# Picked attention rows, whole second tiles and paired score banks in a vision-transformer block

### What is the reference?

```python
def attention(x, Wq, bq, Wk, bk, Wv, bv):             # the first one has its weights per head
    q, k, v = heads(x, Wq, bq), heads(x, Wk, bk), heads(x, Wv, bv)
    w = softmax(einsum('bhsd,bhtd->bhst', q, k) / sqrt(16))
    return einsum('bhst,bhtd->bshd', w, v)

tokens = concat([cls, patches @ W_map + b_map]) + positions      # 128 x 197 x 192, K = 768
x = (tokens - mean_of_image) / sqrt(var_of_image + eps) * ln_w + ln_b
h = tokens + attention(x, ...)
h = h + attention(layernorm(h), ...) @ w_proj + b_proj
f = (relu(layernorm(h) @ W1.T + b1) @ W2.T + b2) @ Wo.T + bo
out = h + layernorm(f) * gamma + beta
```

### What does the change do?

The four rows of a quad's output are no longer transposed with the identity but multiplied by a matrix that picks 68 of the 128 columns: 16 columns of each of 4 heads, and one column of each with its sum. Matmuls, copies and additions that took the second tile with 69 rows take it with 128 rows; the buffers have padding for that, and two instructions on the two tiles become one. The scores have two pairs of adjacent banks, one for each tile, and one exponential reads a pair (788 columns). The mean and variance of an image are summed in free columns of a maxima bank instead of a bank of the table. The table of jobs and the order within a quad are changed to suit, and the second image's `down` product moves from step 1 to step 6.

```diff
-JOBS = [("down_0", "c3", 0), ("down_1", "c3", 1), ("ot1_0", "c1", 0), ("ot1_1", "c1", 1),
+JOBS = [("down_0", "c3", 0), ("down_1", "c3", 0), ("ot1_0", "c1", 0), ("ot1_1", "c1", 1),
         ("mt2", "c2", 2), ("ot1_2", "c1", 0),
-        ("emb_0", "e", 3), ("emb_1", "e", 4), ("xt2_0", "c1", 2), ("xt2_1", "c1", 1),
-        ("g2_0", "c1", 0), ("g2_1", "c1", 1), ("g2_2", "c1", 0), ("mean", "e", 1), ("var", "e", 1),
+        ("emb_0", "e", 3), ("emb_1", "e", 4), ("xt2_0", "c1", 1), ("xt2_1", "c1", 2),
+        ("g2_0", "c1", 0), ("g2_1", "c1", 3), ("g2_2", "c1", 0),
         ("ot2_0", "c2", 0), ("ot2_1", "c2", 1), ("mt1", "a", 2), ("ot2_2", "c2", 0),
-        ("v1_0", "a", 3), ("v1_1", "a", 4), ("xt1_0", "e", 2), ("xt1_1", "e", 1),
-        ("at_0", "c2", 3), ("at_1", "c2", 4), ("g1_0", "e", 0), ("proj_0", "c2", 2), ("proj_1", "c2", 3),
-        ("g1_1", "e", 1), ("g1_2", "e", 4), ("v2_0", "c1", 0), ("v2_1", "c1", 2),
-        ("ft_0", "c2", 3), ("ft_1", "c2", 4), ("up", "c2", 1)]
-ORDER = ["scores", "maxima", "scores", "maxima", "scores", "scores", "maxima", "values"]
+        ("v1_0", "a", 3), ("v1_1", "a", 4), ("xt1_0", "e", 1), ("xt1_1", "e", 2),
+        ("at_0", "c2", 3), ("at_1", "c2", 4), ("g1_0", "e", 0), ("proj_0", "c2", 1), ("proj_1", "c2", 2),
+        ("g1_1", "e", 3), ("g1_2", "e", 4), ("v2_0", "c1", 0), ("v2_1", "c1", 1),
+        ("ft_0", "c2", 2), ("ft_1", "c2", 3), ("up", "c2", 0)]
+ORDER = ["scores", "scores", "maxima", "scores", "scores", "maxima", "values", "maxima"]
...
-RING = [2, 3, 4]
-assert STEPS % len(RING) == 0
+PAIRS = [(1, 2), (3, 4)]
+MEAN, VAR = 400, 408
+MEAN_STEP, VAR_STEP = 8, 14
...
-        work = [bank(f"work{k}") for k in range(NBANK)]
-        sc_bank = [work[k] for k in RING]
+        sc_bank = [ctx.enter_context(nc.psum_tensor(f"sc_bank{k}", [P, 2, 512], F32)) for k in range(2)]
+        work = [bank("work0")] + [sc_bank[k][:, half, :] for k in range(2) for half in range(2)]
...
-                nc.scalar.copy(down[0:ROWS[0], 2 * b, :], work[k][0:ROWS[0], 0:D])
-                nc.scalar.copy(down[0:ROWS[1], 2 * b + 1, :],
-                               work[k][0:ROWS[1], D:2 * D]).then_inc(read[k], 1)
+                nc.scalar.copy(down[:, 2 * b:2 * b + 2, :].rearrange("p t d -> p (t d)"),
+                               work[k][:, 0:2 * D]).then_inc(read[k], 1)
...
+                    if q in (3, 5):
+                        evacuate_values((q - 3) // IMGS)
                     if above(QUADS * number + q - 1):
 
                         act.wait_ge(av_full, QUADS * number + q - 1)
-                    for j in range(4):
-                        hp, T = j // 2, j % 2
-                        step = 4 * q + j
-                        act.wait_ge(sc_full, STEPS * number + step + 1)
+                    for T, R in enumerate(ROWS):
+                        act.wait_ge(sc_full, STEPS * number + 4 * q + 2 * T + 2)
                         nc.scalar.activation(
-                            probs[0:ROWS[T], q % 2, T, 2 * hp:2 * hp + 2, :],
-                            sc_bank[step % len(RING)][0:ROWS[T], 0:2 * S].rearrange("p (h s) -> p h s", h=2),
+                            probs[0:R, q % 2, T, :, :].rearrange("p (k h) s -> p k h s", k=2),
+                            sc_bank[T][0:R, :, 0:2 * S].rearrange("p k (h s) -> p k h s", h=2),
                             ACT.Exp, scale=float(DH) ** -0.5).then_inc(exp_done, 1)
-                        if j == 0 and q in (3, 5):
-                            evacuate_values((q - 3) // IMGS)
-                        between(step)
+                        between(2 * q + T)
...
-                    for T in range(2):
-                        R = ROWS[T]
-                        last = nc.scalar.copy(
-                            val[s][0:R, 2 * b + T, :, 0:DH],
-                            work[k][0:R, T * D:(T + 1) * D].rearrange("p (h d) -> p h d", h=HEADS))
-                    last.then_inc(read[k], 1)
+                    nc.scalar.copy(
+                        val[s][:, 2 * b:2 * b + 2, :, 0:DH].rearrange("p t h d -> p (t h) d"),
+                        work[k][:, 0:2 * D].rearrange("p (h d) -> p h d", d=DH)).then_inc(read[k], 1)
...
+                if step == MEAN_STEP:
+                    dve.wait_ge(mean_full, i + 3)
+                    nc.vector.tensor_reduce(mean_img[:], mx_bank[0][:, MEAN:MEAN + 2 * IMGS].rearrange("p (t b) -> p b t", t=2),
+                                            AX.X, ALU.add).then_inc(mean_read, 1)
+                    dve.wait_ge(mean_read, i + 3)
+                    for T, R in enumerate(ROWS):
+                        nc.vector.tensor_tensor(dev_img[0:R, T, :], mv_img[0:R, T, :, 0], mean_img[0:R, :],
+                                                ALU.subtract).then_inc(dev_done, 1)
+
+                if step == MEAN_STEP + 1:
+                    dve.wait_ge(dev_done, 2 * (i + 3))
                     nc.vector.tensor_tensor(sq_img[:], dev_img[:], dev_img[:], ALU.mult).then_inc(sq_done, 1)
-                if step == 10:
+                if step == MEAN_STEP + 2:
                     dve.wait_ge(sq_done, i + 3)
                     nc.vector.tensor_tensor(e_img[:], sq_img[:], mv_img[:, :, :, 1],
                                             ALU.add).then_inc(e_done, 1)
-                if step == 15:
-                    k, count = B.job("var")
-                    dve.wait_ge(full[k], count)
-                    nc.vector.tensor_scalar(var_img[:], work[k][:, 0:IMGS], LN_EPS, None,
-                                            ALU.add).then_inc(read[k], 1)
+                if step == VAR_STEP:
+                    dve.wait_ge(var_full, i + 3)
+                    nc.vector.tensor_reduce(var_sum[:], mx_bank[0][:, VAR:VAR + 2 * IMGS].rearrange("p (t b) -> p b t", t=2),
+                                            AX.X, ALU.add).then_inc(var_read, 1)
+                    dve.wait_ge(var_read, i + 3)
+                    nc.vector.tensor_scalar(var_img[:], var_sum[:], LN_EPS, None, ALU.add).then_inc(varimg_done, 1)
...
-                for T in range(2):
-                    R = ROWS[T]
-                    last = nc.vector.tensor_tensor(dst[0:R, 2 * b + T, :], work[k][0:R, T * D:(T + 1) * D],
-                                                   other(2 * b + T, T, R), ALU.add)
-                last.then_inc(read[k], 1)
+                nc.vector.tensor_tensor(dst[:, 2 * b:2 * b + 2, :],
+                                        work[k][:, 0:2 * D].rearrange("p (t d) -> p t d", t=2),
+                                        other, ALU.add).then_inc(read[k], 1)
...
             def scores_of(scores, step):
 
                 s, u, number, rings = scores
-                b, h0, T = step_of(step)
+                q, j = divmod(step, 4)
+                four, b = divmod(q, IMGS)
+                T, half = divmod(j, 2)
                 if step == 0:
                     pe.wait_ge(mrows_in[s], 16 * (u + 1))
-                if step < len(RING) and above(rings[step]):
-                    pe.wait_ge(read[RING[step]], rings[step])
-                if above(STEPS * number + step + 1 - len(RING)):
-                    pe.wait_ge(exp_done, STEPS * number + step + 1 - len(RING))
+                if q == 0 and half == 0:
+                    for k, count in rings(T):
+                        if above(count):
+                            pe.wait_ge(read[k], count)
+                pairs = 2 * QUADS * number + 2 * q + T
+                if half == 0 and above(pairs - 1):
+                    pe.wait_ge(exp_done, pairs - 1)
                 for h in (0, 1):
+                    head = 4 * four + 2 * half + h
                     last = nc.tensor.matmul(
-                        sc_bank[step % len(RING)][0:ROWS[T], h * S:(h + 1) * S],
-                        part(stack_k[s], KM, h0 + h, b, COLS[T]),
-                        part(stack_q[s], KM, h0 + h, b, slice(0, S)), start=True, stop=True)
+                        sc_bank[T][0:ROWS[T], half, h * S:(h + 1) * S],
+                        part(stack_k[s], KM, head, b, COLS[T]),
+                        part(stack_q[s], KM, head, b, slice(0, S)), start=True, stop=True)
                 last.then_inc(sc_full, 1)
 
             def times_values(scores, q):
 
                 s, u, number, rings = scores
                 four, b = divmod(q, IMGS)
-                pe.wait_ge(exp_done, STEPS * number + 4 * (q + 1))
+                pe.wait_ge(exp_done, 2 * QUADS * number + 2 * (q + 1))
...
-                    last = nc.tensor.transpose(ps[0:R, n * P:(n + 1) * P], attT[:, four, b, COLS[T]], ident)
+                    last = nc.tensor.matmul(ps[0:R, n * PICK:(n + 1) * PICK], attT[:, four, b, COLS[T]], pick,
+                                            start=True, stop=True)
...
-                            last = nc.tensor.matmul(ps[0:ROWS[T], T * D:(T + 1) * D],
-                                                    xT_[half][:, b, COLS[T]], w[half],
```

(127 more changed lines are left out.)

23 lines of the change are left out of this document (6 added, 17 removed).

### What does the profiler show before the change?

One profiled execution on the slowest core, in us unless ns is written; L12 is line 12 of the kernel. 1 busy time (PEld: TensorE's weight loads), 2 busy tenths in 40 slices (PEclk: granted clock), 3 DMA queues, 4 the chain that ended last, 5 costly groups with the idle time before them and its releaser, 6 DMA issues.

```text
span 4160.2 us, 118697 instructions
## 1 busy us (share of the span) xinstructions
PE 3979.1 (96%) x37256; PEld 2933.9 (71%) x37256; DVE 2844.3 (68%) x8798; ACT 2490.4 (60%) x6081; POOL 2117.6 (51%) x2759
## 2 busy tenths in 40 slices
PE   6999999999999999999999999999999999999986
PEld 4677777777777777777777777777777777777763
DVE  3676676677676776776776776776766766766762
ACT  1466666666666566566566666666666666666654
POOL 3454554554554555555555555555555555555532
PEclk8999999999999999999999999999999999999997
DMA  3445445545545545545544544554554554454431
GB/s 100 85 78 90 84 74 90 86 72 90 88 71 89 83 79 87 81 82 85 82 83 82 83 85 79 83 87 79 81 89 80 79 88 83 77 89 84 75 53 27
DMA packets 384896, 337.45 MB, mean 81 GB/s; under 512 B 51792, under 2 KB 376528, under 8 KB 376528
## 3 DMA queue, kind: packets, MB, share of 16 engines
q1 hardware_dynamic: 384848, 336.83, 49.3%
HBM read 81.23 MB, written 19.37 MB: 24 GB/s over the span
## 4 chain that ended last, share of the span: by engine, by line
PE 70%; DVE 9%; ACT 9%; issue 7%; POOL 3%; SPq 1%; DVEq 0%; DMA 0%; ACTq 0%; POOLq 0%
PE work L1030 12%; PE av_bank L944 11%; PE work L929 9%; PE mx_bank L893 9%; PE work L988 8%; PE work L999 7%; PE work L955 5%; ACT probs L511 3%; PE work L975 3%; DVE maxes L653 3%; PE work L1132 2%; PE work L1010 2%; ACT xn L553 2%; POOL rstd L400 2%; DVE bst L709 1%
## 5 line engine op out<-in xcount | busy, mean ns | idle before, releaser
L653 DVE TENSOR_REDUCE maxes<-mx_bank 128x2 f32<-128x394 f32 (+1 forms) x3072 | 1635.6, 559 | 653.2 <-PE mx_bank L893 640.2
L511 ACT ACTIVATE probs<-work 128x394 f32<-128x394 f32 (+1 forms) x3072 | 1333.8, 499 | 436.7 <-PE work L929 427.2
L893 PE MATMUL mx_bank<-stack_k,stack_q 96*128 96x197 bf16 (+1 forms) x6144 | 1020.8, 253 | 48.3 <-DVE maxes L653 19.7
L929 PE MATMUL work<-stack_q,stack_k 99*128 99x197 bf16 (+1 forms) x6144 | 959.8, 252 | 24.9 <-ACT probs L511 19.4
L383 POOL TENSOR_TENSOR parts<-rest,ones 128x394 bf16<-128x394 f32 x384 | 323.5, 842 | 967.8 <-DVE rest L696 967.8
L893 PEld LDWEIGHTS mx_bank<-stack_k,stack_q 96*128 96x128 bf16 (+1 forms) x6144 | 545.0, 107 | 303.6 <-DVE maxes L653 162.1
L929 PEld LDWEIGHTS work<-stack_q,stack_k 99*128 99x128 bf16 (+1 forms) x6144 | 524.6, 105 | 273.7 <-ACT probs L511 183.6
L944 PE MATMUL av_bank<-probs,val 128*32 128x197 f32 x12288 | 660.9, 336 | 9.6 <-ACT probs L511 1.3
L1030 PE MATMUL work<-const,xin 128*128 128x192 f32 (+1 forms) x3072 | 543.8, 327 | 0.7 <-DVE down_b L643 0.7
L1030 PEld LDWEIGHTS work<-const,xin 128*128 128x128 f32 (+1 forms) x3072 | 455.7, 166 | 27.8 <-DVE down_b L643 1.2
L944 PEld LDWEIGHTS av_bank<-probs,val 128*32 128x32 f32 x12288 | 321.8, 109 | 201.9 <-ACT probs L511 70.4
(11 more groups left out here) (120 smaller groups left out, 5879.0 us busy)
## 6 DMA issues: line engine op xcount, KB each, us to landing
xin<-x_dram SPq DMA_DIRECT2D x64, 1182.0 KB, 5.2
stack_q<-parts SPq DMA_DIRECT2D x768, 98.5 KB, 3.6
stack_k<-parts SPq DMA_DIRECT2D x768, 98.5 KB, 5.0
stack_q<-parts SPq DMA_DIRECT2D x768, 49.2 KB, 4.4
stack_k<-parts SPq DMA_DIRECT2D x768, 49.2 KB, 2.4
out_dram<-res SPq DMA_DIRECT2D x64, 192.0 KB
out_dram<-res SPq DMA_DIRECT2D x64, 103.5 KB
const<-const_dram SPq DMA_DIRECT2D x1, 3683.0 KB, 11.7
```

Of the source, the lines that this page charges most:

```text
L511: nc.scalar.activation(probs[0:ROWS[T], q % 2, T, 2 * hp:2 * hp + 2, :], sc_bank[step % len(RING)][0:ROWS[T], 0:2 * S].rearrange("p (h s) ...
L653: nc.vector.tensor_reduce(maxes[0:ROWS[T], 2 * b + T, h:h + 2], mx_bank[step % 2][0:ROWS[T], 0:2 * S].rearrange("p (h s) -> p h s", h=2), ...
L893: last = nc.tensor.matmul(mx_bank[step % 2][0:ROWS[T], h * S:(h + 1) * S], part(stack_q[s], KS, h0 + h, b, COLS[T]), part(stack_k[s], KS, ...
L929: last = nc.tensor.matmul(sc_bank[step % len(RING)][0:ROWS[T], h * S:(h + 1) * S], part(stack_k[s], KM, h0 + h, b, COLS[T]), part(stack_q[ ...
```

### How fast was the old version?

| | |
|---|---|
| time, median of 3 runs | 4167.65 us (4166.68 to 4169.83) |
| the profiled execution | 4162.02 us, span 4160.2 us, granted TensorE clock 0.987 |
| TensorE matmuls busy | 3979.1 us (96%) |
| TensorE weight loads busy | 2933.9 us (71%) |
| VectorE busy | 2844.3 us (68%) |
| ScalarE busy | 2490.4 us (60%) |
| GpSimd busy | 2117.6 us (51%) |
| the chain that ended last | TensorE 70%, VectorE 9%, ScalarE 9%, issue 7%, GpSimd 3% |

### What happened to the run time?

The edit cost 1.2% of the run time.

The changed kernel takes 4215.32 us (median, 4214.8 to 4219.65) against 4167.16 us before on the same chip: a ratio of 1.0117, 95% interval 1.0099 to 1.0134. It is slower by 48 us, where 150 us less were forecast.

A forecast was written before the change was run, and what follows sets the result against it. TensorE's work, 2.0 us a quad, was taken as the bound quads could come near, with VectorE holding some above; 2.8 - 0.8 + 0.4 = 2.4 us a body, times 64 about 150 us, gave 4020 us, 8 in 10 between 3930 and 4110.

The forecast's parts named there:

- paired score banks: In the two attention cores of each body: 1.4 us less in each core, 2.8 us for two.
- the picked rows: Six times a body, eight fp32 passes of 68 columns, some 0.72 us, replace four transposes of 0.59 us: 0.8 us more.
- merged instructions: On the chain behind the second core, merged copies and additions give back about 0.4 us a body.
- Two exponentials of 499 ns become one of 860 ns: On ScalarE in each quad: one exponential of 788 columns, estimated at 860 ns, replaces two; 0.28 us less a quad.
- A quad has 2.0 us of work for TensorE and up to 0.3 us of waiting: Of 2.27 us between values products, 2.0 us are TensorE work and up to 0.3 us waiting for exponentials.
- My own row: The prediction's TensorE times in a quad: values product 0.81 us, fourteen score and maxima matmuls 0.37/4 us each or less.
- VectorE will hold some quads above that: In the cores, three reductions of 559 ns a quad and row statistics keep some quads above TensorE's 2.0 us.
- whole second tiles change little: Second tiles taken whole were expected to change little; no time was put on them in the sum.
- The way to the other side: Score pairs locked to long exponentials: quad stays at 2.27 us, dearer picked rows and weight loads remain; about 4230 us; slower 0.09.

### Why was the prediction wrong?

A body (64 of them make the kernel) has two attention cores of six quads each; a quad is eight score matmuls, six maxima matmuls and one values product. Forecast were 2.8 us a body won by paired score banks, 0.8 us lost to the picked rows and 0.4 us won by merged instructions.

The main cause of the measured slowdown is the picked rows. Put into the kernel before alone they cost 2.5% (4265.6 us against 4162.9 us); taken out of the changed kernel they give back 1.5%, and what is left is faster than before (4150.3 us, ratio 0.9969). In parts of 4167 us the change is: pairs of banks with the image sums, the new order and the new table -22 us (ratio 0.9947), whole second tiles +9 us (0.9969 against 0.9947), picked rows +62 us (1.0117 against 0.9969), together +49 us; 48 us were measured.

The main cause of the wrong forecast is another one: the paired banks. The sum forecast 154 us less and missed by 202 us, and 157 us of that is their term, 2.8 us a body where 0.35 us was measured. Whole tiles and merged instructions make 35 us (26 us forecast as won, 9 us lost), the picked rows 11 us (51 us forecast, 62 us measured).

- *Two exponentials of 499 ns become one of 860 ns, twice in a quad, which frees 0.28 us of it on ScalarE.* Right, and a little low: 822 ns, 0.35 us a quad.
- *A quad has 2.0 us of work for TensorE and up to 0.3 us of waiting.* This step failed first. The work is 2.13 us: with paired banks a quad takes that, and it stays there when VectorE's reductions are shortened by a third. My own row, taken as it stands, is near that: 0.81 + 14 x 0.37/4 us is 2.10 us, and calling it 2.0 us made up to 0.3 us of the 0.17 us that were left to win. Most matmuls do go at 0.34/4 us or a little more, but the step of two maxima matmuls ahead of a values product took 0.26 us and not 0.17 us (2063.57 to 2063.83 us in the changed kernel), the one behind it about 0.20 us. So there was half as much to win: 0.14 us a quad, 1.7 us in the twelve quads of a body if nothing else held them, and the kernel before gave up 0.07 us of that when its reductions alone were shortened.
- *VectorE will hold some quads above that; 1.4 us less in each core.* The mechanism was named and its size missed. The pairs alone brought 0.17 us in the first core and 0.20 us in the second, 0.35 us a body and not 2.8. The rest was not ScalarE's to give: with VectorE's maxima reductions cut from 561 to 356 ns, by reading half the columns, the kernel took 4034.4 us with the pairs and 4115.7 us without, so they are then worth 81 us rather than 20. VectorE has three reductions of 0.56 us in a quad of 2.13 us, and what else it does there (row statistics, rests, image sums) puts it last in the chain: at the start of the second core (0.87 us gone once reductions were short), in the later quads, and at the end of a core, where the new order reads the last maxima step after the last but one values product and a TensorE product waits for what VectorE makes of it. That end takes 3.63 us with the pairs and 2.95 us before, which in the first core eats up most of the 0.85 us won ahead of it. The pairs were not run with the old order, so how much of this is the order's doing stays open.
- *The picked rows cost 0.8 us a body.* In the changed kernel they cost about 1.0 us (62 us in all), and that this is near is luck: the price of one bundle of four rows was too low, and that two bundles of six hide in a wait was not foreseen. Put into the kernel before alone they cost 103 us, 1.6 us a body. A bundle takes 0.84 us and not 0.72, against 0.59 us for four transposes: 0.25 us times six, 1.5 us. (The product behind a core's last bundle was 0.05 us longer too, 5.90 and 1.58 us where 5.85 and 1.53 us stood.) I priced a pass by the mean of a product whose stationary tiles have 128 and 69 columns and whose moving side has 128 and 64, 0.096 us; a pass of 68 moving columns measured 0.105 us. So the moved columns alone don't set it. When that same product got second tiles of 128 stationary columns with the moving side unchanged, its 16 passes went from 1.58 to 1.78 us, so a pass this short is at least in part paced by the columns of its stationary tile. A product with 192 moving columns (`proj`) took 2.80 us with either tile. That the picked product's passes are paced so too fits (it has twice the transposes' weight loads: 2048 + 1024 records where 1536 stood), but was not isolated. In the changed kernel one bundle in three falls into a wait for VectorE, which leaves 62 us of the 103 us.
- *Merged copies and additions give 0.4 us, and whole second tiles change little.* The 0.4 us did not come. From the end of the second core to the next `up` it is 12.87 us with 69 rows and 12.95 us with whole tiles (transposes in both): the additions went from 0.63 to 0.57 us and the copy of the values from 0.42 to 0.36, and the 0.20 us more of the values product with its longer stationary tiles took more than that.
- *The way to the other side, 4230 us: pairs locked to long exponentials, the quad at 2.27 us.* The number is near and the way is not this one: the quad went to 2.13 us. Waits for exponentials are nearly gone (8.2 + 2.6 us of weight-load idle in the whole run). The kernel got slower by the part I had priced as the small one, while the part that was to pay for it paid an eighth.

The Trainium skill says in "TensorE: Matmul & The Clock Gate", Terms, that on trn2 the transpose mode is 4 times faster for FP32. Here a transposed tile of the bundle took 0.59/4 = 0.147 us with 128 moving columns, and a picked tile 0.84/4 = 0.21 us with 68; so the advantage is real in this trace, but smaller: 1.4 times for a tile, about 2.7 times for a moving column. The same page of the Trainium skill says under "Weight-path perf modes" that the fast weight load is not used for FP32 input; the trace agrees in so far as a load of 128 columns has a mean of 190 ns in the picked rows (fp32) and of 101 ns in the maxima's matmuls (bf16). It is not the whole of the difference, for a transpose's load of 128 fp32 columns took 139 ns.

### What carries over to other kernels?

Before a transpose is replaced by a smaller fp32 matmul, count its passes and weight loads and not its columns alone: half the columns in two passes was 1.4 times dearer here. Before a faster producer is paid for, look at who is second: an engine with 1.7 us of work in each 2.13 us step, and other duties between, becomes the last one in the chain as soon as the first is relieved, and the change shows its worth (81 us and not 20) only once that engine is shortened too. And when matmuls of different kinds alternate, don't round the sum of a step's matmuls down, and don't take a stretch of the chain without a gap for proof that the engine is at its own pace: the quad of 2.27 us had no gap either. Cut the other engine's share, and see whether the step moves.

### What did the runs show of the hardware?

- One exponential over two adjacent PSUM banks, 788 columns, took 822 ns against 499 ns for 394: 0.82 ns for each further column, and no sign of a price for crossing from bank to bank (two of 499 ns are 176 ns more).
- A step of two bf16 matmuls took 0.17 us between other bf16 matmuls, and 0.26 us when a column-tiled fp32 product followed it (2063.57 to 2063.83 us, and 0.27 us from 2065.68 us, in the changed kernel). What makes the difference was not isolated.
- A tile's stationary side has a price where little is streamed: 59 more stationary columns in 8 of 16 passes cost 0.20 us (1.58 to 1.78 us) with 128 or 64 columns streamed in a pass, and nothing (2.80 us both) with 192.
